# Output product, x tiles, halo rows and second norm between an attention and a feed-forward block: order of work changed

### What does this kernel compute?

```python
# layer 0
x = x + 0.5 * ffn0(layernorm(x))
x = x + attn0(layernorm(x))
x = x + 0.5 * ffn0(layernorm(x))
# layer 1: x + 0.5 * ffn1, x + attn1 (a linear recurrence), x + 0.5 * ffn1

def attn0(x):            # 16 heads of 64
    q, k, v = split(x @ W_qkv.T)
    w = softmax(q @ k.T / 8)
    return concat_heads(w @ v) @ W_o.T + b_o

def ffn0(x):             # 1024 -> 4096 -> 1024
    h = bit_linear(x, w1)          # rows quantised to 8 bits by their maximum, weights to -1, 0, 1
    h = silu(depthwise_conv1d(h))  # 3 taps along the tokens
    return bit_linear(h, w2)
```

### What does the change do?

Of the 24 early groups of the output product, the first three run six products each in steps 2 to 17, and take their seventh (ec = 6) from step 18 on; the first waits for the output weights and the sixth pair. The first 12 tiles of x are loaded ahead of the sixth pair's `head_out`. The halo rows are loaded through GpSimd's queue, after the last `inverse`. The transposes of block 0 stand two stores earlier in SyncE's queue. Block 1's norm runs four chunks later in the second FFN, and its quantisation at chunks 25, 27, 29, 31 instead of 21, 24, 27, 30. The bias shares the semaphore of the output weights.

```diff
@@ -95,6 +95,7 @@
 
     S.xt = sems("s_xt", 4)
     S.xh = sem("s_xh")
+    S.xh1 = sem("s_xh1")
     S.ln_a = sem("s_ln_a")
     S.ln_v = sem("s_ln_v")
     S.ln_r = sem("s_ln_r")
@@ -298,16 +299,17 @@
         if f == 0:
             sp.dma_start(FB.hx, xh_in.ap()).then_inc(S.xh, 16)
             return
+        sp.wait_ge(S.op_v, 24 + 22)
         for b in range(3):
             if b == 0:
                 x_stored(sp, 3)
                 src = xb_d.ap()[QT - 2:QT, :]
             else:
                 src = a_tile(4 * b + 3)[126:128, :]
-            sp.dma_start(FB.hx[4 * b:4 * b + 2, :], src).then_inc(S.xh, 16)
+            sp.dma_start(FB.hx[4 * b:4 * b + 2, :], src).then_inc(S.xh1, 16)
             sp.dma_start(FB.hx[4 * b + 2:4 * b + 4, :],
-                         a_tile(4 * b + 4)[0:2, :]).then_inc(S.xh, 16)
-        sp.dma_start(FB.hx[12:16, :], a_tile(4)[0:4, :]).then_inc(S.xh, 16)
+                         a_tile(4 * b + 4)[0:2, :]).then_inc(S.xh1, 16)
+        sp.dma_start(FB.hx[12:16, :], a_tile(4)[0:4, :]).then_inc(S.xh1, 16)
 
     def halo_turn(sp, f):
         sp.wait_ge(S.h_a, 4 * f + 4)
@@ -439,8 +441,9 @@
                     w1_load(sp, f, 1, (hc - 29) // 2)
             elif hc % 2 == 1 and hc // 2 + 4 < 16:
                 w1_load(sp, f, 0, hc // 2 + 4)
-            if hc in (21, 24, 27, 30):
-                ln_turn(sp, f, 1, (hc - 21) // 3)
+            if hc in ((21, 24, 27, 30) if first else (25, 27, 29, 31)):
+                ln_turn(sp, f, 1, (hc - 21) // 3 if first
+                        else (hc - 25) // 2)
         if first:
             w1_load(sp, f, 1, 2)
             w1_load(sp, f, 1, 3)
@@ -972,11 +975,12 @@
                 dve.wait_ge(S.wm_v, 7)
                 dve.tensor_scalar(wst[:, 10:11], wst[:, 8:9], 0.5 / 127.0,
                                   None, ALU.mult).then_inc(S.wm_v, 1)
-            if hc == 9:
+            z = hc if first else hc - 4
+            if z == 9:
                 ln_var(dve, f, 1)
-            if hc in (13, 15, 17, 19):
-                ln_amax(dve, f, 1, (hc - 13) // 2)
-            if hc == 19:
+            if z in (13, 15, 17, 19):
+                ln_amax(dve, f, 1, (z - 13) // 2)
+            if z == 19:
                 ln_scale(dve, f, 1)
         edges()
         amax(0, 14)
@@ -1032,7 +1036,7 @@
 
     def halo_sums(act, f):
         hst = FB.hst
-        act.wait_ge(S.xh, 16 if f == 0 else 128)
+        act.wait_ge(*((S.xh, 16) if f == 0 else (S.xh1, 112)))
         if f == 1:
             act.wait_ge(S.lq_a, 40)
         act.activation(FB.junk[0][0:NHALO, :], FB.hx, AF.Identity,
@@ -1222,12 +1226,14 @@
                 silu(0, hc // 2 - 1)
             elif hc >= 3:
                 absolute(0, hc // 2 - 1)
-            if hc in (1, 3, 5, 7):
-                ln_sums(act, f, 1, hc // 2)
-            if hc == 11:
+            z = hc if first else hc - 4
+            if z in (1, 3, 5, 7):
+                ln_sums(act, f, 1, z // 2)
+            if z == 11:
                 ln_rstd(act, f, 1)
-            if hc in (21, 24, 27, 30):
-                ln_quant(act, f, 1, (hc - 21) // 3)
+            if hc in ((21, 24, 27, 30) if first else (25, 27, 29, 31)):
+                ln_quant(act, f, 1, (hc - 21) // 3 if first
+                         else (hc - 25) // 2)
         silu(0, 15)
         absolute(0, 15)
         act.wait_ge(S.e_v, 7 * f + 6)
@@ -1307,7 +1313,7 @@
             ln_center(pool, 0, 0)
         else:
             x_stored(pool, 15)
-            pool.wait_ge(S.xh, 128)
+            pool.wait_ge(S.xh1, 112)
             l_load_ow(pool)
         ln_center(pool, f, 1)
         chain_edges(0)
@@ -1337,7 +1343,6 @@
     S.a_wv = sem("s_a_wv")
     S.a_wqk = sems("s_a_wqk", 2)
     S.a_wo = sem("s_a_wo")
-    S.a_bo = sem("s_a_bo")
     S.a_65 = sems("s_a_65", 3)
     S.a_nm = sems("s_a_nm", 2)
     S.a_ao = sems("s_a_ao", 2)
@@ -1436,8 +1441,19 @@
     def a_tile(ti):
         return AB.res[A_TILES.index(ti)]
 
+    def part_order():
+        r = [(m, ec) for m in range(3) for ec in range(6)]
+        r += [(m, 6) for m in range(3)]
+        return r + [(m, ec) for m in range(3, 24) for ec in range(7)]
+
+    A_PARTS = part_order()
+
     def a_part_upto(g):
-        return 0 if g < 12 else (g - 11) * 168 // 52
+        if g < 2:
+            return 0
+        if g < 18:
+            return (g - 1) * 18 // 16
+        return 18 + (g - 17) * 150 // 46
 
     def a_loads(sp, w):
         if w == 1:
@@ -1575,14 +1591,14 @@
         heads(1)
         for t in range(8):
             maxima(t, 1)
+            if t == 6:
+                for j in range(12):
+                    res_load(j)
             head_out(t, 0)
             if t < 7:
                 maxima(t + 1, 0)
             if t < 6:
                 heads(t + 2)
-            if t == 6:
-                for j in range(12):
-                    res_load(j)
             head_out(t, 1)
             if t == 6:
                 for j in range(12, 16):
@@ -1591,8 +1607,7 @@
                     w1_load(sp, 1, 0, g)
         for j in range(16):
             ti = A_TILES[j]
-            if j == 11:
-                halo_load(sp, 1)
+            if j == 9:
                 for tt in range(4):
                     ln_turn(sp, 1, 0, tt)
             sp.wait_ge(S.op_v, 24 + 2 * j + 2)
@@ -1730,9 +1745,11 @@
                              start=(ec == 0), stop=(ec == DC - 1))
 
         def part(k):
-            m, ec = k // 7, k % 7
+            m, ec = A_PARTS[k]
             if k == 0:
-                pe.wait_ge(S.a_wo, 128)
+                pe.wait_ge(S.a_wo, 144)
+                pe.wait_ge(S.no_v, 6)
+            if k == 18:
                 pe.wait_ge(S.no_v, 7)
             if ec == 0:
                 if m == 0:
@@ -2018,7 +2035,7 @@
         def add_bias(j):
             pool.wait_ge(S.a_res[j % 4], 16 * (j // 4 + 1))
             if j == 4:
-                pool.wait_ge(S.a_bo, 16)
+                pool.wait_ge(S.a_wo, 16)
             pool.tensor_tensor(a_res(j), a_res(j), AB.bo[:, :], ALU.add
                                ).then_inc(S.a_rb, 1)
 
@@ -2028,7 +2045,7 @@
         clear_rows(2)
         pool.wait_ge(S.o_v, n_o(0, 3, 1, 3))
         pool.dma_start(AB.bo[:, :], bass.AP(bo_in, 0, [[0, 128], [1, D]])
-                       ).then_inc(S.a_bo, 16)
+                       ).then_inc(S.a_wo, 16)
         a_load_wqk(pool, 2)
         for t in range(8):
             if t + 3 < 8:
@@ -2048,11 +2065,13 @@
             denominators(t, 1)
             if t == 6:
                 pool.wait_ge(S.va_p, 64 * 6)
+                pool.wait_ge(S.a_wo, 16)
                 for ec in range(DC):
                     pool.dma_start(AB.wo[:, ec * D:(ec + 1) * D],
                                    woT.ap()[ec * 128:(ec + 1) * 128, :]
                                    ).then_inc(S.a_wo, 16)
         inverse(7, 1)
+        halo_load(pool, 1)
```

### What did one profiled run look like?

One profiled execution on the slowest core, in us unless ns is written; L12 is line 12 of the kernel. 1 busy time (PEld: TensorE's weight loads), 2 busy tenths in 40 slices (PEclk: granted clock), 3 DMA queues, 4 the chain that ended last, 5 costly groups with the idle time before them and its releaser, 6 DMA issues.

```text
span 2858.9 us, 38517 instructions; the slowest of 8 cores (2840.5 to 2858.9 us)
## 1 busy us (share of the span) xinstructions
PE 2416.7 (85%) x10996; PEld 1046.6 (37%) x10996; DVE 1840.8 (64%) x2795; ACT 1688.7 (59%) x2108; POOL 336.6 (12%) x279
## 2 busy tenths in 40 slices
PE   0556788996899999999999786768889999998998
PEld 0222233442333444444443232323434444443443
DVE  3586958773397778777778524678587733434445
ACT  3987957564325666666666654778575542444441
POOL 1000101000300100100100050201010013001111
PEclk9978899997999999999999997889999999999999
DMA  9557652448411201201101602542526475223232
GB/s 301 146 166 229 202 173 63 148 91 215 100 16 23 38 9 30 38 9 31 31 9 28 169 12 98 137 130 67 166 60 177 108 205 88 42 48 75 52 81 89
DMA packets 260952, 278.59 MB, mean 97 GB/s; under 512 B 173136, under 2 KB 176592, under 8 KB 260752
## 3 DMA queue, kind: packets, MB, share of 16 engines
q1 hardware_dynamic: 230608, 252.01, 31.4%
q0 software_dynamic: 29392, 23.80, 5.5%
q10 hardware_dynamic: 752, 0.33, 0.1%
HBM read 206.55 MB, written 39.98 MB: 86 GB/s over the span
## 4 chain that ended last, share of the span: by engine, by line
PE 58%; DVE 13%; DMA 10%; issue 9%; ACT 7%; SPq 2%; POOL 1%; DVEq 0%; ACTq 0%; POOLq 0%
PE fb L606 11%; PE aups L1659 8%; PE lb L2448 7%; PE apps L1713 7%; PE asps L1697 7%; PE fb L563 5%; PE ajps L1630 3%; PE lb L2470 3%; DVE fbig L819 3%; DVE amx L1809 2%; PE lb L2398 2%; DMA fbig<-w1h 1%; DMA fbig<-wq 1%; DVE facc L837 1%; ACT fbig L1154 1%
## 5 line engine op out<-in xcount | busy, mean ns | idle before, releaser
L1809 DVE TENSOR_REDUCE amx<-aups 128x1 f32<-128x512 f32 x1024 | 659.9, 686 | 166.2 <-PE aups L1659 161.3
L1931 ACT ACTIVATE aet<-asps 128x1024 bf16<-128x1024 f32 x512 | 523.0, 1024 | 259.7 <-PE asps L1697 256.3
L563 PE MATMUL fb<-fxsc,fw1r 128*128 128x512 bf16 x2048 | 523.3, 399 | 103.8 <-DVE fbig L823 69.1
L606 PE MATMUL fb<-fbig 128*128 128x512 fp8e4 x2048 | 496.9, 391 | 73.2 <-ACT fbig L1183 31.1
L1659 PE MATMUL aups<-ahd 128*128 128x512 bf16 x1024 | 354.8, 379 | 37.2 <-DVE amx L1809 13.9
L563 PEld LDWEIGHTS fb<-fxsc,fw1r 128*128 128x128 fp8e4 x2048 | 202.7, 102 | 377.5 <-issue 180.8
L606 PEld LDWEIGHTS fb<-fbig 128*128 128x128 bf16 x2048 | 203.9, 100 | 332.2 <-issue 109.3
L1713 PE MATMUL apps<-aet,avt 128*65 128x512 bf16 x1024 | 304.9, 379 | 5.3 <-ACT aet L1931 2.9
L1697 PE MATMUL asps<-ahd 128*128 128x512 bf16 x1024 | 304.1, 380 | 0.8 <-ACT avt L1922 0.8
L819 DVE SCALAR_TENSOR_TENSOR fbig<-fb,cw2sb,fbig 128x511 f32<-128x511 f32 x256 | 190.8, 745 | 118.6 <-ACT fbig L1154 117.7
L1154 ACT ACTIVATE fbig<-fb,cbsb,cw2sb 128x512 f32<-128x512 f32 x256 | 197.0, 770 | 89.5 <-PE fb L563 85.9
(11 more groups left out here) (252 smaller groups left out, 2426.5 us busy)
## 6 DMA issues: line engine op xcount, KB each, us to landing
fw2f<-w2h SPq DMA_DIRECT2D x64, 512.0 KB, 4.8
fbig<-wq SPq DMA_DIRECT2D x120, 256.0 KB, 3.2
fw1r<-wq SPq DMA_DIRECT2D x112, 256.0 KB, 3.5
fbig<-w1h SPq DMA_DIRECT2D x32, 512.0 KB, 12.9
fxt<-x SPq DMA_DIRECT2D x16, 512.0 KB, 10.6
fbig<-x SPq DMA_DIRECT2D x8, 1024.0 KB, 8.2
ahd<-aqkb SPq DMA_DIRECT2D x32, 256.0 KB, 4.6
fbig<-xbd SPq DMA_DIRECT2D x8, 1024.0 KB, 8.4
```

The source lines that it names most:

```text
L563: m = pe.matmul(ps[:, :], sl[:, o + dc * 128:o + (dc + 1) * 128], xr[:, dc * 512:(dc + 1) * 512], start=(dc == 0), stop=(dc == DC - 1))
L606: m = pe.matmul(FB.bank[4 + tt][:, :], FB.xi2[:, hc * 512 + tt * 128: hc * 512 + (tt + 1) * 128], FB.w2r[H % 4][:, (hc % 4) * 512: (hc % 4 ...
L1809: dve.tensor_reduce(AB.mx[t % 2][:, c:c + 1], AB.ups[hh][:, :], axis=AX.X, op=ALU.max).then_inc(S.p1_v, 1)
L1931: act.activation(AB.et[g % 3][:, :], AB.sps[g % 2][:, :], AF.Exp, scale=0.125).then_inc(S.ex_a, 1)
```

### How long did it take before?

| | before |
|---|---|
| median of 3 runs | 2863.28 us (2861.16 to 3101.98) |
| profiled execution: its own time | 2860.77 us |
| profiled execution: span of the slowest core | 2858.9 us (cores 2840.5 to 2858.9) |
| TensorE busy | 2416.7 us (85%) |
| VectorE busy | 1840.8 us (64%) |
| ScalarE busy | 1688.7 us (59%) |
| GpSimd busy | 336.6 us (12%) |
| chain that ended last: TensorE, VectorE, DMA, issue | 58%, 13%, 10%, 9% |

### Did it help?

About level: a run takes 0.31% more time than it did.

| | before | after |
|---|---|---|
| median | 2863.28 us (2860.72 to 3101.98, 7 runs) | 2873.79 us (2868.95 to 3039.98, 7 runs) |
| ratio to before | | 1.0031, 95% interval 1.0019 to 1.0044 |
| profiled execution: its own time | 2860.77 us | 2868.95 us |
| its span, slowest core | 2858.9 us (2840.5 to 2858.9) | 2867.1 us (2850.6 to 2867.1) |
| TensorE, VectorE, ScalarE, GpSimd busy | 2416.7, 1840.8, 1688.7, 336.6 us | 2414.9, 1840.8, 1688.4, 340.0 us |

The runs over 3000 us are executions in which the clock of a die was lower; the ratio leaves them out, the medians do not. The kernel became slower by 0.31%, about 9 us (5 to 13). Apart from some 3 us of GpSimd no engine got more work: what grew is waiting.

The account below looks back on a forecast made before the run. The prediction held that the change removes no arithmetic and only reorders waits between the sixth head pair and the first feed-forward block's second half. Terms of plus 2, plus 5, minus 7, minus 4, plus 3 sum to minus 1: 2861 us, range 2847 to 2874.

Parts of the forecast that it names:

- The x tiles beside the denominators: Sixth head pair: x tiles load while its denominators travel, so VectorE waits for two slowed links; plus 5 us, an estimate.
- Output product's early groups: Attention's output product: wait for output weights begins at step three, ends 8 us sooner; 12 lost, 8 to 10 gained, plus 2.
- The transposes ahead of the halo rows and stores: First norm's transposes, issued ahead of halo rows and seven stores: ScalarE's 8.88 us wait mostly goes; minus 7 us.
- The later sums: Sums behind the attention: they no longer hold ScalarE 4.97 us for x; minus 4 us.
- the last norm tile nearer the stage's end: Last norm tile quantised one block nearer the stage's end, weight and x loads behind it go out later; plus 3 us.
- one way to the other side: Early x loads stall VectorE for the whole chain, 12 us rather than 5, and weights land later still: 2873 us.

### Why was the prediction wrong?

It forecast about no change (2861 us, the terms summing to minus 1 us), and the kernel became slower: 2873.79 us against 2863.28, a ratio of 1.0031 (1.0019 to 1.0044). The main cause is one transfer moved onto another: the 12 tiles of x, 6 MB, now travel at the start of the head pair stage t = 6 (pairs count from 0, t = 7 is the last), beside the chain of denominator transfers of the pair before. VectorE, which was busy 85.1 of 100 us there, waits at two instructions for that chain, 4.52 and 2.68 us on core 3. That stage went from 99.6 to 107.2 us on the median core. With the loads held back by some 11 us, until those transfers had landed, it was 99.4 to 99.6 us on all eight cores, with all else as changed.

Point by point:

- The x tiles beside the denominators, forecast plus 5 us: the mechanism was right, the size 7.6 us. The step that failed is the price of the slowed chain: from one link (one transfer of the chain, for which the next one waits) that took 5.79 us under load, the forecast allowed some 5 us for two. Three links were slowed, those of 4 KB to 8.2 and 5.0 us from 1.8 and 1.7, that of 256 KB to 9.2 from 3.7; VectorE's two waits took 4.6 to 7.2 us, by core. The forecast put nothing for what follows a wait: TensorE stood still with VectorE, its granted clock then was 0.50 for 3.4 to 6.8 us on seven of eight cores, and on core 3 VectorE's waits for TensorE grew by 2.3 us. The Trainium skill, "DMA: Bandwidth & Descriptors", section "Issuing engines are not separate DMA queues", says that transfers from SyncE, ScalarE and GpSimd run on the same 16 DMA engines and interleave whichever engine started them. The trace agrees for two of them: loads in SyncE's queue, 74.9% of the engines' time, stretched three transfers in GpSimd's queue by 3.3 to 6.4 us each.
- Output product's early groups, forecast plus 2 us: right in kind, 4.0 us in size. The forecast said that the new wait for the output weights begins ten steps sooner and ends only 8 us sooner, 12 us lost against 8 to 10 gained; that is 2 to 4 us, and it took the lower end. Measured on core 3 from the stage's start: the stop began 12.2 us sooner and ended 7.6 us sooner, and grew from 18.17 to 22.74 us. With the old order of the groups alone put back, the last pair's stage was 117.2 us instead of 121.6 (117.6 before).
- The transposes ahead of the halo rows and stores, forecast minus 7 us: 6.0 us. ScalarE's wait for them fell from 8.88 to 2.88 us, and the way from the last normalisation to the next block's first product from 43.7 to 37.6 us on the median core. This held in every variant.
- The later sums, forecast minus 4 us, and the last norm tile nearer the stage's end, forecast plus 3: together plus 0.4 us. ScalarE's 4.97 us wait for x did go, but TensorE then stood 8.28 us for its next weight tile (before, 3.42 us for VectorE and 2.92 us for that tile), which SyncE's queue issues behind the x tiles, and ScalarE waited 6.42 us for TensorE instead. The forecast took a wait off one engine without asking which transfer is next in the same queue. No run separated these two terms.
- Not in the forecast: the rest of the second FFN was 2.1 us shorter; no run looked for the reason.

The forecast named one way to the other side, 2873 us, if the early loads stalled VectorE for 12 us rather than 5 and the weights landed later still. The measured time meets that figure, and lies just inside the stated range of 2847 to 2874 us, by luck: the stage grew by 7.6 us and not by 12, the weights let TensorE go on 20.7 us after their first issue where the forecast had put some 20, and the later sums, which it still counted as a gain, gave none.

With the measured sizes the stages from t = 6 on sum to 7.6 + 4.0 + 0.3 - 6.0 + 0.4 - 2.1 + 0.1 = 4.3 us over the medians; from the start of stage t = 6 to the end the median core grew by 3.1 us and the slowest by 5.2. The time is that of the slowest core and grew by 5 to 13 us. In the two profiled executions the stages account for it: the slowest core (core 3 before, core 1 after) reached stage t = 6 at 1516 us in both, and needed 1342.7 us from there before and 1351.3 us after; the spans are 2858.9 and 2867.1 us. That is one execution each, and the cores reach stage t = 6 spread over 8 us before and 5 us after (1508 to 1516 and 1511 to 1516 us), in code that the change does not touch.

Of the runs' times, beside that of the change itself, only that with the weights sooner is clear of the kernel before: with the output weights loaded at the start of stage t = 6 and the x tiles in their old place, the last pair took 97.7 us on every core, and the ratio was 0.9945 (0.9921 to 0.9970). The stop of the kernel before, which showed as a wait for the normalisation of the pair t = 6, was thus for the greater part the weights' transfer too, since the last denominator links stood behind the weights in GpSimd's queue (13.35 us for 4 KB, 2.92 us without them). Whether the reordered groups add to this gain is not shown, as no run had the weights sooner with the old order; an estimate leaves them about 4 us. The other combinations moved the stages as expected, but their ratios (0.9988 to 1.0024) have intervals that hold 1.

### What carries over to other kernels?

Before work is moved ahead of a wait, look for the next input it needs: here the early products waited for weights that came only 7.6 us sooner than what they had been freed from, while 12 us of other work moved behind the wait. When a large load is moved, ask which small, latency-bound transfers are then under way, who stands waiting for them, and how much room there is: on core 3 the slowed chain cost VectorE 7.2 us in the new place and 0.32 us in the old one. Holding the load back until they have landed cost nothing in that stage. A wait that names a producer may be set by what stands ahead of that producer's transfer in the same queue.

### What did the hardware show?

- A transfer of 4 KB in GpSimd's queue took 1.8 us from issue to landing alone and 8.2 us while SyncE's queue was loading tiles and the core's transfers ran at a mean of 229 GB/s; one of 256 KB took 3.7 and 9.2 us.
- A transfer of 4 KB issued behind 2 MB of weights in its own queue took 13.35 to 13.87 us, against 1.7 us alone and 2.92 us with the weights loaded elsewhere, beside the same loads in SyncE's queue.
- After TensorE had stood still for 4.08 us in stage t = 6 its granted clock was 0.50 (1.2 GHz) for 3.4 us, and two products took 1.06 us instead of 0.59. Over stage t = 7 of core 3 the mean granted clock was 0.93 before, 0.90 after the change, and 1.00 with the stop gone.
- With the stop gone, the last pair took 97.7 us on all eight cores, where with it the cores differed by 3 to 4 us (116.0 to 119.6 us before, 121.1 to 124.2 after).
